# Key chunks of the exponentials added on GpSimd ahead of the softmax sums in cross-attention

### What does this kernel compute?

```python
qh = (q @ Wq + bq).reshape(B, LQ, HEADS, D_K).transpose(0, 2, 1, 3)
kh = (k @ Wk + bk).reshape(B, LKV, HEADS, D_K).transpose(0, 2, 1, 3)
vh = (v @ Wv + bv).reshape(B, LKV, HEADS, D_K).transpose(0, 2, 1, 3)
scores = jnp.einsum('bhqd,bhkd->bhqk', qh, kh) * scale
attn = jax.nn.softmax(scores, axis=-1)
out = jnp.einsum('bhqk,bhkd->bhqd', attn, vh)
concat = out.transpose(0, 2, 1, 3).reshape(B, LQ, D_MODEL)
return concat @ Wo + bo
```

### What was edited?

GpSimd adds the two key chunks of a group's four exponential tiles into a block of 128 x (4 x 256), of which there are two. The sums are then made from this block by half the products, in a function of their own that runs one group behind the value products; that of the last group stands behind the first half of the key projection. Each group of heads has its own bank (4 to 7); the transposes of x move to banks 0 and 1, and the projected values wait for the banks of groups 2 and 3. The reciprocal goes into the output tile, the context has one buffer, and the order of ScalarE's, VectorE's and GpSimd's work in the step is changed as shown. Names of semaphores and the same change of banks on ScalarE and VectorE are left out.

```diff
-        cx = [sb(f"cx{i}", [P, CT, L]) for i in range(2)]
+        cx = sb("cx", [P, CT, L])
...
-        rec = sb("rec", [P, L])
+        both = [sb(f"both{i}", [P, GH, L]) for i in range(2)]
+        bv_rows = both[0][:, :, :].rearrange("p h n -> p (h n)")[:, 0:KT * P].rearrange("p (k n) -> p k n", k=KT)
...
             def load(b, par):
-                after(sp, cx_los, b, back=2)
-                sp.dma_start(cx[par][:, :, :], io["ctxt"][index(b)].rearrange("(k p) t -> p k t", p=P)).then_inc(cx_in[par], 16)
+                after(sp, cx_los, b, back=1)
+                sp.dma_start(cx[:, :, :], io["ctxt"][index(b)].rearrange("(k p) t -> p k t", p=P)).then_inc(cx_in[par], 16)
                 after(sp, x_bo, b, back=2)
                 sp.dma_start(xr[par][:, :, :], io["x1"][index(b)].rearrange("(c p) d -> p c d", p=P)).then_inc(xr_in[par], 16)
...
             def transpose_x(b, par):
                 landed(pe, xr_in, b, par)
                 for j in range(2):
 
-                    after(pe, vs, b, back=1)
+                    after(pe, exps, b, back=2)
+                    after(pe, q_los, b, back=1)
                     for k in (2 * j, 2 * j + 1):
                         for c in range(NC):
-                            last = pe.transpose(bank[6 + j][:, (k % 2) * L + c * P:(k % 2) * L + (c + 1) * P],
+                            last = pe.transpose(bank[j][:, (k % 2) * L + c * P:(k % 2) * L + (c + 1) * P],
...
             def project_keys(b, j):
                 after(pe, cx_los, b)
-                after(pe, outs, b, GROUPS - 1 + j, 2)
+                after(pe, outs, b, j + 1, 2)
...
             def project_values(b, c):
-                after(pe, xt_los, b)
+                after(pe, cx_los, b)
+                after(pe, outs, b, c + 3, 2)
+                after(pe, vs, b, back=1)
...
-            def weigh(b, par, g):
+            def weigh(b, par, g, newest):
 
                 after(pe, exps, b, GH * (g + 1))
-                after(pe, vs, b)
+                after(pe, vs, newest)
                 if g >= 2:
-                    after(pe, outs, b, g - 1)
+                    after(pe, outs, b, g + 1, 1)
                 else:
                     after(pe, y_s, b, 4, 1)
-                for left, lhs in ((0, v[par]), (L, None)):
-                    for c in range(NC):
-                        for j in range(GH):
-                            h = GH * g + j
-                            last = pe.matmul(bank[4 + g % 2][j * DH:(j + 1) * DH, left:left + L],
-                                             ones[:, :] if lhs is None else lhs[:, c, h * DH:(h + 1) * DH],
-                                             pt[:, h % SLOTS, c * L:(c + 1) * L], start=c == 0, stop=c == NC - 1)
+                for c in range(NC):
+                    for j in range(GH):
+                        h = GH * g + j
+                        last = pe.matmul(bank[4 + g][j * DH:(j + 1) * DH, 0:L], v[par][:, c, h * DH:(h + 1) * DH],
+                                         pt[:, h % SLOTS, c * L:(c + 1) * L], start=c == 0, stop=c == NC - 1)
+                last.then_inc(av_mm.sem, 1)
+
+            def weight_sums(b, g):
+                after(pe, boths, b, g + 1)
+                for j in range(GH):
+                    last = pe.matmul(bank[4 + g][j * DH:(j + 1) * DH, L:2 * L], ones[:, :], both[g % 2][:, j, :], start=True, stop=True)
                 last.then_inc(pv_mm.sem, 1)
...
                 for g in range(1, GROUPS):
                     for j in range(GH):
                         scores(b, par, g * GH + j, ahead)
-                    weigh(b, par, g - 1)
-                weigh(b, par, GROUPS - 1)
+                    weigh(b, par, g - 1, plus(b, 1) if ahead else b)
+                    if g > 1:
+                        weight_sums(b, g - 2)
+                weigh(b, par, GROUPS - 1, plus(b, 1) if ahead else b)
+                weight_sums(b, GROUPS - 2)
...
                 for j in range(2):
                     if ahead > 1:
                         project_keys(mb_, j)
+                    if j == 0:
+                        weight_sums(b, GROUPS - 1)
                 maxes_of(2)
...
             def values(b, par, c):
                 after(act, v_mm, b, c + 1)
-                after(act, pv_mm, b, back=2)
+                after(act, av_mm, b, back=2)
...
                 after(act, st_mm, b, h + 1)
                 g = h // GH
                 if h % GH == 0:
-                    after(act, pv_mm, b, (g - 1) if g >= 2 else GROUPS + g - 1, 0 if g >= 2 else 1)
+                    after(act, av_mm, b, (g - 1) if g >= 2 else GROUPS + g - 1, 0 if g >= 2 else 1)
+                    after(act, boths, b, (g - 1) if g >= 2 else GROUPS + g - 1, 0 if g >= 2 else 1)
                 act.activation(pt[:, h % SLOTS, :], bank[h % GH][:, :], ACT.Exp, scale=SCALE).then_inc(exps.sem, 1)
...
                     exponent(b, h)
                     if h == H2 - GH - 1 and ahead > 1:
                         context_high(mb_, par)
-                    if h == H2 - 3:
+                    if h == H2 - 1:
                         out_high(b, 0)
                 out_high(b, 1)
+                if ahead > 1:
+                    x_high(mb_)
                 out_high(b, 2)
                 if ahead > 1:
-                    x_high(mb_)
+                    high(mb_, par, k_mm, 4, bk, k_hi, k_his, kst_in)
                 out_high(b, GROUPS - 1)
                 if ahead > 1:
-                    high(mb_, par, k_mm, 4, bk, k_hi, k_his, kst_in)
                     for c in range(NC):
                         values(mb_, par, c)
...
             def normalize(b, g):
-                bk_ = bank[4 + g % 2]
+                bk_ = bank[4 + g]
                 after(dve, pv_mm, b, g + 1)
                 after(dve, outs, b, g)
-                dve.reciprocal(rec[:, :], bk_[:, L:2 * L]).then_inc(recs.sem, 1)
+                after(dve, o_los, b, g + 1, 1)
+                dve.reciprocal(o[:, g, :], bk_[:, L:2 * L]).then_inc(recs.sem, 1)
                 after(dve, recs, b, g + 1)
-                after(dve, o_los, b, g + 1, 1)
-                dve.tensor_tensor(o[:, g, :], bk_[:, 0:L], rec[:, :], ALU.mult).then_inc(outs.sem, 1)
+                dve.tensor_tensor(o[:, g, :], bk_[:, 0:L], o[:, g, :], ALU.mult).then_inc(outs.sem, 1)
...
             def step(b, par, ahead):
                 nb, np_, mb_ = plus(b, 1), 1 - par, plus(b, 2)
-                for g in range(GROUPS):
+                for g in range(GROUPS - 1):
                     normalize(b, g)
...
                 some(range(0, 2))
                 if ahead > 1:
                     x_low(mb_)
+                normalize(b, GROUPS - 1)
                 some(range(2, 4))
                 if ahead > 1:
                     low(mb_, par, k_his, 4, bk, k_hi, k_lo, k_los, kst_in)
...
             def context_low(b, par):
                 after(pool, cx_his, b)
-                pool.tensor_tensor(cx_lo[:, :, :], cx[par][:, :, :], cx_hi[:, :, :].bitcast(F32), ALU.subtract)\
+                pool.tensor_tensor(cx_lo[:, :, :], cx[:, :, :], cx_hi[:, :, :].bitcast(F32), ALU.subtract)\
                     .then_inc(cx_los.sem, 1)
+
+            def both_chunks(b, g):
+                after(pool, exps, b, GH * (g + 1))
+                after(pool, pv_mm, b, (g - 1) if g >= 2 else GROUPS + g - 1, 0 if g >= 2 else 1)
+                first = GH * g % SLOTS
+                chunks = pt[:, first:first + GH, :]
+                pool.tensor_tensor(both[g % 2][:, :, :], chunks[:, :, 0:L], chunks[:, :, L:2 * L], ALU.add).then_inc(boths.sem, 1)
...
             def step(b, par, ahead):
+                for g in range(GROUPS):
+                    both_chunks(b, g)
+                    if g >= 2:
+                        out_low(b, g - 2)
                 if ahead > 1:
                     context_low(plus(b, 2), par)
-                for g in range(GROUPS):
-                    out_low(b, g)
+                out_low(b, GROUPS - 2)
+                out_low(b, GROUPS - 1)
```

More of the change, by code:

```diff
@@ L1161, in cross_layer @@
         bv = sb("bv", [P, KT])
-        bv_rows = sb("bv_rows", [P, KT, P])
         bo = sb("bo", [P, D])
         xr = [sb(f"xr{i}", [P, NC, D]) for i in range(2)]
-        cx = [sb(f"cx{i}", [P, CT, L]) for i in range(2)]
+        cx = sb("cx", [P, CT, L])
         cx_hi = sb("cx_hi", [P, CT, L], F32R)
@@ L1200, in cross_layer @@
         st_mm = sig("st_mm", H2)
+        av_mm = sig("av_mm", GROUPS)
         pv_mm = sig("pv_mm", GROUPS)
@@ L1221, in cross_layer @@
         cx_los = sig("cx_los", 1)
+        boths = sig("boths", GROUPS)
         o_los = sig("o_los", GROUPS)
@@ L1340, in _ @@
         def _(pe):
-            for x in (xt_mm, k_mm, q_mm, v_mm, sm_mm, st_mm, pv_mm, mt_mm, wo_mm):
+            for x in (xt_mm, k_mm, q_mm, v_mm, sm_mm, st_mm, av_mm, pv_mm, mt_mm, wo_mm):
                 x.open(pe)
@@ L1526, in context_high @@
                 after(act, v_mm, b, back=1)
```

(8 more changed lines are left out.)

### Where does the old version spend its time?

The page is one execution under the profiler, slowest core; times in us unless marked ns, Lnnn a source line. Parts: engine busy times, 40 slices in busy tenths (PEclk is TensorE's granted clock), DMA queues, the critical chain, the costliest instruction groups (busy, mean ns, idle before and its releaser), DMA issues. The chain is left out here.

```text
span 1927.5 us, 40124 instructions
## 1 busy us (share of the span) xinstructions
PE 1788.4 (93%) x14248; PEld 1489.0 (77%) x14248; DVE 1158.9 (60%) x2059; ACT 698.8 (36%) x1450; POOL 468.6 (24%) x552
## 2 busy tenths in 40 slices
PE   3999999999999997689999999999869999999998
PEld 2778888888888875567787777777558989889896
DVE  5576777777777764367777777777644233333323
ACT  6444445544444431434434434443331111111111
POOL 3234444444444331212312222221200000000000
PEclk8899999999999997889999999999879999999999
DMA  4111121111111110735455444544160110101010
GB/s 137 23 32 46 50 57 41 41 42 42 41 41 55 43 43 12 215 84 139 110 126 125 122 122 123 128 114 116 46 215 23 43 44 22 44 22 44 22 44 22
DMA packets 165801, 137.68 MB, mean 71 GB/s; under 512 B 65136, under 2 KB 135792, under 8 KB 165744
## 3 DMA queue, kind: packets, MB, share of 16 engines
q1 hardware_dynamic: 165744, 136.93, 25.8%
HBM read 57.70 MB, written 28.31 MB: 45 GB/s over the span
## 5 line engine op out<-in xcount | busy, mean ns | idle before, releaser
L92 PE MATMUL f_bank<-f_xt_hi,f_w 128*128 128x256 f32 x1024 | 292.3, 285 | 1.8 <-DVE f_xt_lo L2003 1.8
L94 PE MATMUL f_bank<-f_xt_hi,f_w 128*128 128x256 f32 x1024 | 290.2, 283 | 0.0
L93 PE MATMUL f_bank<-f_xt_lo,f_w 128*128 128x256 f32 x1024 | 288.6, 282 | 0.0
L2013 DVE TENSOR_SCALAR f_hq<-f_bank,f_b 128x256 fp8e4<-128x256 f32 x128 | 61.8, 483 | 253.0 <-ACT f_hq L1969 252.3
L1969 ACT ACTIVATE f_hq<-f_bank,f_b 128x256 fp8e4<-128x256 f32 x128 | 60.5, 473 | 402.6 <-PE f_bank L94 402.6
L92 PEld LDWEIGHTS f_bank<-f_xt_hi,f_w 128*128 128x128 f32 x1024 | 193.9, 189 | 3.9 <-issue 2.1
L93 PEld LDWEIGHTS f_bank<-f_xt_lo,f_w 128*128 128x128 f32 x1024 | 194.6, 190 | 0.4
L94 PEld LDWEIGHTS f_bank<-f_xt_hi,f_w 128*128 128x128 f32 x1024 | 192.6, 188 | 0.0
L1645 DVE TENSOR_REDUCE c_mx<-c_bank 128x2 f32<-128x512 f32 x256 | 164.9, 686 | 36.8 <-PE c_bank L1395 36.8
L1560 ACT ACTIVATE c_pt<-c_bank 128x512 f32<-128x512 f32 x256 | 132.2, 615 | 89.6 <-PE c_bank L1412 89.6
L1660 DVE RECIPROCAL c_rec<-c_bank 128x256 f32<-128x256 f32 x64 | 112.5, 1758 | 53.9 <-PE c_bank L1428 52.3
(11 more groups left out here) (225 smaller groups left out, 4514.7 us busy)
## 6 DMA issues: line engine op xcount, KB each, us to landing
c_kst<-c_k_hi SPq DMA_DIRECT2D x128, 128.0 KB, 2.3
c_qst<-c_q_hi SPq DMA_DIRECT2D x128, 128.0 KB, 3.4
d_xt<-in_xt SPq DMA_DIRECT2D x16, 518.0 KB, 4.5
d_xn<-in_x SPq DMA_DIRECT2D x16, 512.0 KB, 3.6
x_scratch<-d_xn SPq DMA_DIRECT2D x16, 512.0 KB, 2.8
c_xr<-x_scratch SPq DMA_DIRECT2D x16, 512.0 KB, 4.7
c_kst<-c_k_lo SPq DMA_DIRECT2D x64, 128.0 KB, 2.3
c_qst<-c_q_lo SPq DMA_DIRECT2D x64, 128.0 KB, 3.2
```

Of the source, the lines that this page charges most:

```text
L92: pe.matmul(out, lhi, rhi, start=first, stop=False)
L93: pe.matmul(out, lhi, rlo, start=False, stop=False)
L94: return pe.matmul(out, llo, rhi, start=False, stop=last)
L2013: dve.tensor_scalar(hq[:, par, m, :], bank[j % 4][:, L:2 * L], b1[:, m:m + 1], 0.0, ALU.add, ALU.max, saturate=False)\
```

### How long did it take before?

| what | value |
|---|---|
| time, median of 3 runs | 1927.88 us (1926.77 to 1928.43) |
| the profiled execution's own time | 1929.35 us |
| its span | 1927.5 us |
| TensorE matmul busy | 1788.4 us (93%) |
| TensorE weight load busy | 1489.0 us (77%) |
| VectorE busy | 1158.9 us (60%) |
| ScalarE busy | 698.8 us (36%) |
| GpSimd busy | 468.6 us (24%) |

### What happened to the run time?

Run time went up by 2.4%.

The changed kernel takes 1973.34 us (median of 4 runs, 1969.4 to 1975.34), the one before 1927.33 us beside it. The ratio is 1.0236, with a 95% interval from 1.0217 to 1.0254: about 46 us slower. The profiled spans are 1970.1 and 1927.5 us.

What follows compares the result with a forecast made beforehand. TensorE was taken to set the pace, saving 1.9 us per batch but waiting for GpSimd's low part of the context. A net 1.5 us for 14 batches, about +21 us, gave 1949 us, range 1930 to 1968; slower 0.81.

Steps and rivals of the forecast that it cites:

- The price and the place of the additions: GpSimd's four 128x1024 adds per batch: about 2.39 us each, 9.6 us per batch, none before the preceding batch's row scales end.
- TensorE's wait for the low part of the context: Before the key projection: GpSimd makes that part behind the adds, so TensorE stands still and starts keys about 1.8 us later.
- The half us for handing over: Between GpSimd's low part of the context and TensorE's keys: about half a us, moving the keys' start from 923.05 to 923.6.
- The saving: Half of TensorE's sum products go: about 0.49 us per group, 1.9 us per batch, some 31 us over 16 batches.
- the net of 1.5 us for each batch: Net loss counted for each of the 14 batches that prepare a later one, about +21 us; nothing for the last two.
- The slide of VectorE: The fourth sum comes behind the first keys, so VectorE's last normalization and row maxima slide, with little slack; no separate size.
- the 21 us forecast: Whole kernel: the predicted slowdown, 1.5 us for each of 14 batches.
- The strongest counter-case: GpSimd's adds run well under 2 us each, the low part is in time, near 1902 us; chance of faster 0.13.

### Why the direction was right and the size was not

The prediction said slower, 1949 us with 1968 as the upper bound; the median is 1973.34 us. The main cause of the outcome is two delays that the change puts around the cheap additions, and not the additions' own time. GpSimd makes the low part of the context behind all four additions, so that TensorE stands still for 2.3 us a step (the work on one batch; 36.6 us before) and in eight of 13 steady steps then runs for a while at half its clock; with the low part made ahead of the fourth addition the time ratio fell from 1.0236 to 1.0084. And the softmax sums run one group late, so that VectorE's divisions start later in each step (the first at 11.42 against 9.56 us, the third at 16.67 against 15.49 us); this order, with half of the products and without any addition, still took 1.0044. In the changed kernel the first delay hides most of the second: in a step in which the clock holds, VectorE idles 1.10 us ahead of its last division until the sums behind the late keys come. By the ratios to the kernel before, as one change was put on another (in another order of the rows the parts could divide otherwise):

| what is added | ratio | its part |
|---|---|---|
| half of the sum products alone | 0.9886 | -1.1%, about 22 us saved |
| the late order of sums and divisions, with its banks and buffers, no additions | 1.0044 | +1.6%, about 30 us |
| the additions, with the context's low part early | 1.0084 | +0.4%, about 8 us |
| the context's low part behind them, as in the change | 1.0236 | +1.5%, about 29 us |

The direction came from the wait that the prediction had named; even without this wait the changed kernel is slower than the one before, through the late order, which the prediction had not priced. Point by point:

- **The price and the place of the additions were right.** The forecast was 2.39 us each, first one behind the row scales of the batch ahead; they take 2.42 us and begin right there, 7.6 us into the step.
- **TensorE's wait for the low part of the context came as forecast, but a little smaller.** The keys were to start 1.8 us later than before; they start 1.3 us later (20.05 against 18.72 us into the step). GpSimd's list came out as added up: its low part of the context was to end 19.9 us into the step and ends at 20.0. The half us for handing over, for which the prediction named no row, is the rest: TensorE starts 0.05 us behind that end (926.88 and 926.93).
- **The saving was too large.** The prediction took all of TensorE's 1.9 us a step. With half of the products alone and nothing on GpSimd a step falls by only 1.3 us, from 36.63 to 35.34, because TensorE then waits 0.46 us for the last exponentials, and VectorE, which works without a pause for another engine from its third division on, gets the sums of that division only 1.29 us earlier.
- **The step that failed is the net of 1.5 us for each batch, with nothing for the clock.** Even where the clock held, a step takes 2.2 us more. The prediction had the keys 1.8 us late and counted less than that for the whole step, without a reason. What came is 1.3 us for the late keys and 0.8 us behind their start (18.80 us from there to the end of the step, against 17.99): the sums of the last group, which it had placed behind the first keys, take 0.66 us of TensorE there (the products of the keys around them start 0.78 us apart instead of 0.12), a term that its sum left out.
- **The slide of VectorE was named, but only for the fourth group.** All divisions start late, because the first sums stand in TensorE's program behind the next four score products and the next value products. Before, VectorE had 1.4, 0.6 and 0.7 us of idle time ahead of its first three divisions. This takes up part of the delay; at the third division 1.2 us are left, and from there its list has no slack. In the change that limit lies just below TensorE's wait. With the context's low part moved ahead of the fourth addition, the wait is gone and steps still take 37.53 us, 0.9 more than before; with one reciprocal of 1.76 us taken out of that kernel they fall to 36.04 us. So there VectorE sets the end of the step.
- **A cost was missing: the clock.** Behind a wait of 2.34 us the granted clock fell to 0.50 and the step took 40.0 us instead of 38.8. Eight such steps cost about 10 us, nearly half of the gap between the 21 us forecast and the 42.6 us by which the spans differ. With 18 products in the place of the wait whose result is overwritten, the clock stayed at 1.00, every steady step took 38.83 to 38.87 us, and the ratio fell from 1.0236 to 1.0177. The Trainium skill, "TensorE: Matmul & The Clock Gate", section "What's actually happening", says that the throttled state is the default and that "activity releases the throttle"; this pair of runs agrees, with a granted clock of 0.50 and 1.00 in the same place.
- **The strongest counter-case did not come about.** It needed additions in well under 2 us; they take 2.42. Nor would fast additions have been enough: with half of the products, the late order and no additions at all the kernel took 1937.77 us, 1.0044 of the one before, and not 1902.

How the 30 us of the late order divide between the lag of one group, the last sums behind the first keys and the changed order of VectorE's work was not tried. The traces point to the lag: the third division starts 2.2 us later than with half of the products in the old order (16.43 against 14.20 us), and from there to the end of the step it is 0.2 us less. Nor was it tried why the clock falls in some steps and not in others. The length of the wait does not tell: of the seven steady steps with a wait of 2.33 to 2.35 us the clock fell in four, of the six with 2.26 to 2.28 us also in four.

### What carries over to other kernels?

When work moves to an idle engine, price what that engine makes behind it in program order: one line moved (the low part of the context ahead of the fourth addition) took back 1.5 of the 2.4%. Sums that are made one group late delay whoever uses them, even if they cost half; look in the trace for the engine that works without a pause behind them, here VectorE for about 12 us from its third division on. And add the clock to the price of a wait on TensorE: here it made a wait of 2.3 us cost up to 1.2 us more.

### What did the runs show of the hardware?

VectorE's second scaling of the layer norm (128x512, from and to SBUF) starts 0.04 us behind GpSimd's first addition and takes 2.62 us instead of 0.55 us. It ends about 0.25 us behind the end of that addition (914.46 plus 2.4 us). In the kernel without the additions it takes 0.55 us again. The Trainium skill, "SBUF — State Buffer", section "Who interferes with whom", says that VectorE in a two-port mode, which tensor_scalar can enter, contends with GpSimd for a shared pair of ports, and that the one that issues second "fully blocks"; the trace agrees with 2.62 against 0.55 us. It costs nothing here, as VectorE then still waits 1.17 us for the first sums.

In the groups by shape of 900 to 1300 us of the changed kernel the mean of both scalings is

```profile
L1693 DVE TENSOR_SCALAR c_x<-c_x,c_mv,c_rs 128x512 f32<-128x512 f32 x20 | 31.2, 1559 | 8.3 <-POOL c_rs L1789 8.3
```

against 531 ns before. A mean that nearly triples without a change of the instruction is worth a look at the single ones.
